# A three-stage decoder layer on one core: the opening written out per engine, with the fold transfers moved from SyncE's DMA queue to ScalarE's

## The diff under test

The turns of the opening are taken out of the common `turn` and written out as `opening()` for each engine. The stores of a pair, the loads of pairs 2 to 7 and a new stream of 24 pieces of the matrices (512 KB each, three slots, for the magnitudes alone) are issued by ScalarE; SyncE keeps the repeated values and a second load of the matrices in 12 pieces of 1,024 KB over four slots. A pair's work on TensorE is cut in three parts that stand between the steps of front 0 and its scan. All three sums of magnitudes go through one matmul. In the quantization the rounding pass goes to ScalarE, and two passes stay on VectorE.

```diff
     def around(lo, jobs):
         return [(lo + j % 4, *name) for j, name in enumerate(jobs)]
-    return [("pair", NPAIR // 2, around(4, pair)), ("weight", 3, around(4, weight)), ("front", NCH, front),
+    return [("pair", NPAIR // 2, around(4, pair)), ("weight", 1, around(4, weight)), ("front", NCH, front),
             ("back", NCH - 1, around(4, cross + feed)), ("last_cross", 1, around(0, cross)),
             ("last_feed", 1, around(4, feed))]
...
         gst = [gv[:, u, :, :] for u in range(2)]
-        wraw = area(BK, 8192)
-        thirds = [(4352, 8192), (0, 2176), (2176, 4352)]
-        mags = area(BK + 8192, 1024)
-        S0 = BK + thirds[0][0]
+        NPIECE, PIECE = 12, 2048
+        raw = [area(BK + PIECE * i, PIECE) for i in (1, 0, 2, 3)]
+        NMAG, MAG = 24, 1024
+        stage = [area(BK + MAG * (1 + i), MAG) for i in range(3)]
+        S0 = BK + 4352
         krd = [area(S0 + 512 * u, 512).rearrange("p (b n) -> p b n", b=B) for u in range(2)]
         mp = [area(S0 + 1024 + 256 * u, 256).rearrange("p (h n) -> p h n", h=2) for u in range(2)]
         qtr = [area(S0 + 1536 + 512 * u, 512) for u in range(2)]
...
-            def load_matrix(m, parts):
-                for c in parts:
-                    lo, hi = thirds[c]
-                    if m > 0:
-                        sp.wait_ge(s["wq_done"], 3 * m - 2 + c)
-                    sp.dma_start(wraw[:, lo:hi], ffn[m, :, lo:hi]).then_inc(s["raw_in"], 16)
-            def ship(pair):
-                q, u = pair // 2, pair % 2
-                for a in range(4):
-                    sp.wait_ge(*read_out("pair", q, f"v{a // 2}{a % 2}", u))
-                    sp.dma_start(vd[2 * (a % 2):2 * (a % 2) + 2, 64 * (a // 2):64 * (a // 2) + 64, pair, :],
-                                 vst[u][:, a, :]).then_inc(s[f"v_out{u}"], 16)
-                sp.wait_ge(*read_out("pair", q, "g3", u))
-                if pair + 2 < NPAIR:
-                    sp.dma_start(ring[u], pairs[pair + 2]).then_inc(s[f"ring{u}_in"], 16)
-                if pair == NPAIR - 1:
-                    load_matrix(0, range(0, 1))
-                sp.dma_start(gd[:, pair, :, :].rearrange("b p n -> p b n"), gst[u]).then_inc(s[f"g_out{u}"], 16)
+            def load_piece(j):
+                if j == 0:
+                    sp.wait_ge(s["asum_done"], NMAG)
+                elif j == 1:
+                    sp.wait_ge(s["scanned"], 7)
+                elif j == 2:
+                    sp.wait_ge(*filled("pair", NPAIR // 2 - 1, "g3", 1))
+                elif j >= 4:
+                    sp.wait_ge(s["wlow"], j - 3)
+                c = PIECE * (j % 4)
+                sp.dma_start(raw[j % 4], ffn[j // 4, :, c:c + PIECE]).then_inc(s[f"raw_in{j % 4}"], 16)
...
+            def repeat_values(n, units):
                 for u in units:
                     m, vg = u // 4, u % 4
                     if u == 0:
-                        if after is not None:
-                            sp.wait_ge(*after)
                         sp.wait_ge(*read_out("front", n, "v", 1))
                     elif u == 1:
...
-                    for pair in range(4):
-                        ship(pair)
-                if ahead:
-                    repeat_values(number(ahead), range(0, 4), (s["asum_done"], 24) if quantize_now else None)
+                if ahead:
+                    repeat_values(number(ahead), range(0, 4))
                 if back:
                     b, h = back
                     sp.wait_ge(*read_out("back", k, "dn", 1))
                     sp.dma_start(out[b, C * h:C * h + C, :].rearrange("(i p) n -> p i n", p=P), xs[:, h, :, :]
                                  ).then_inc(s[f"y_out{h}"], 16)
-            steps(sp, turn)
+            def opening():
+                load_x(0, 1)
+                repeat_values(0, range(0, 7))
+                load_piece(0)
+                repeat_values(0, range(7, 8))
+                for j in range(1, 4):
+                    load_piece(j)
+                for u in range(2):
+                    sp.wait_ge(s[f"v_out{u}"], 64 * (NPAIR // 2))
+                    sp.wait_ge(s[f"g_out{u}"], 16 * (NPAIR // 2))
+                for j in range(4, NPIECE):
+                    load_piece(j)
+                load_g(0)
+                repeat_values(1, range(0, 4))
+            steps(sp, opening, turn)
             for h in range(2):
                 sp.wait_ge(s[f"y_out{h}"], 16 * B + 1)
...
-                pe.wait_ge(s["asum_done"], 8 * m + 8)
-                job = use("weight", m, "wsum")
+            def weight_total():
+                pe.wait_ge(s["asum_done"], NMAG)
+                job = use("weight", 0, "wsum")
                 pe.wait_ge(job.freed, job.before)
-                ps, done = job.bank, job.full
-                mm(ps[:, 0:8], onesn, asum, start=True, stop=True).then_inc(done, 1)
+                mm(job.bank[:, 0:NMAG], onesn, asum, start=True, stop=True).then_inc(job.full, 1)
...
+            def opening():
+                fold_in(0)
+                f_turn(0)
+                fold_v(0)
+                fold_g(0)
+                pe.wait_ge(s["pack_in"], 16)
+                f_low_rank(0)
+                fold_in(1)
+                mus(0, "w", "k")
+                mus(0, "v")
+                project(0, "w", ("w1",), ww1, 0, 1, GLO)
+                pe.wait_ge(s["pack2_in"], 16)
+                project(0, "k", ("k",), wk, 0, 2)
+                fold_v(1)
+                f_decay(0)
+                fold_g(1)
+                mus(0, "r")
+                fold_in(2)
+                pe.wait_ge(s["wv_centred"], 2 * KC)
+                for j in range(2):
+                    project(0, "v", ("v", j), wv, j, 2)
+                mus(0, "g")
+                project(0, "r", ("r",), wr, 0, 2)
+                for j in range(2):
+                    project(0, "g", ("g", j), wg, j, 2)
+                fold_v(2)
+                f_reduce(0, range(0, 1))
+                f_bonus(0)
+                fold_g(2)
+                fold_in(3)
+                for u in range(1, 5):
+                    f_reduce(0, range(u, u + 1))
+                    fold_v(u + 2)
+                    fold_g(u + 2)
+                    fold_in(u + 3)
+                f_reduce(0, range(5, 6))
+                fold_v(7)
+                f_reduce(0, range(6, 8))
+                f_var(0)
+                fold_g(7)
+                weight_total()
+                f_spread(0)
+                f_out(0)
+                f_turn(1)
+                f_low_rank(1)
+                mus(1, "w", "k")
+                mus(1, "v")
+                project(1, "w", ("w1",), ww1, 0, 1, GLO)
+                project(1, "k", ("k",), wk, 0, 2)
+                f_decay(1)
+                mus(1, "r")
+                for j in range(2):
+                    project(1, "v", ("v", j), wv, j, 2)
+                mus(1, "g")
+                project(1, "r", ("r",), wr, 0, 2)
+                for j in range(2):
+                    project(1, "g", ("g", j), wg, j, 2)
             pe.wait_ge(s["const_in"], 16)
             pe.wait_ge(s["gn2_done"], 2)
             pe.wait_ge(s["kv_done"], 1)
-            steps(pe, turn)
+            steps(pe, opening, turn)
...
-            def magnitudes(m):
-                act.wait_ge(s["raw_in"], 48 * m + 48)
-                for c in range(8):
-                    if c > 0:
-                        act.wait_ge(s["asum_done"], 8 * m + c)
-                    f(mags, wraw[:, 1024 * c:1024 * c + 1024], ACT.Abs, accum_out=asum[:, c:c + 1]
-                      ).then_inc(s["asum_done"], 1)
+            def refill(pair):
+                q, u = pair // 2, pair % 2
+                nc.scalar.dma_start(ring[u], pairs[pair + 2]).then_inc(s[f"ring{u}_in"], 16)
+            def ship_v(pair):
+                q, u = pair // 2, pair % 2
+                for a in range(4):
+                    act.wait_ge(*read_out("pair", q, f"v{a // 2}{a % 2}", u))
+                    nc.scalar.dma_start(vd[2 * (a % 2):2 * (a % 2) + 2, 64 * (a // 2):64 * (a // 2) + 64, pair, :],
+                                        vst[u][:, a, :]).then_inc(s[f"v_out{u}"], 16)
+            def ship_g(pair):
+                q, u = pair // 2, pair % 2
+                act.wait_ge(*read_out("pair", q, "g3", u))
+                nc.scalar.dma_start(gd[:, pair, :, :].rearrange("b p n -> p b n"), gst[u]).then_inc(s[f"g_out{u}"], 16)
+            def load_stage(j):
+                c = MAG * (j % 8)
+                nc.scalar.dma_start(stage[j % 3], ffn[j // 8, :, c:c + MAG]).then_inc(s[f"stage_in{j % 3}"], 16)
+            def magnitudes(parts):
+                for j in parts:
+                    act.wait_ge(s[f"stage_in{j % 3}"], 16 * (j // 3) + 16)
+                    f(stage[j % 3], stage[j % 3], ACT.Abs, accum_out=asum[:, j:j + 1]).then_inc(s["asum_done"], 1)
+                    if j + 3 < NMAG:
+                        act.wait_ge(s["asum_done"], j + 1)
```

(259 more changed lines are left out.)

67 lines of the change are left out of this document (8 added, 59 removed).

## What the kernel has to compute

```python
# attn: five token-shifted mixes give r, w, k, v, g; 32 heads, keys of 8, values of 16
S = S * exp(-exp(w_t)) + k_t v_t^T            # a scan over the tokens of a batch
o_t = r_t (S_before + bonus * k_t v_t^T)      # then a norm per head, a gate by g, and Wo
# xattn: 16 heads over 64 context positions; its weights do not depend on x
scores = q_r k_r^T ; out = softmax(scores) kv w_kc_kv Wo^T
# ffn: three matrices of 512 x 2048 with ternary weights
wq   = clip(round(w / mean|w|), -1, 1)        # needs the mean of the whole matrix first
gate, up = act_quant(x) wq_gate, act_quant(x) wq_up
out  = act_quant(fwht(silu(gate) * up)) wq_down
```

## The kernel as it stood

| | before |
|---|---|
| time, median of 3 runs (lowest to highest) | 1449.1 us (1444.77 to 1452.68) |
| profiled execution: time, span | 1451.74 us, 1449.9 us |
| TensorE matmuls busy | 1127.7 us, 78% of the span |
| VectorE busy | 887.4 us, 61% |
| ScalarE busy | 548.8 us, 38% |
| GpSimd busy | 319.8 us, 22% |
| mean granted clock of TensorE | 0.885 of full speed |
| bytes moved by DMA | 126.70 MB |

### Its profile

One profiled execution on the slowest core, in us unless ns is written; L12 is line 12 of the kernel. 1 busy time (PEld: TensorE's weight loads), 2 busy tenths in 40 slices (PEclk: granted clock), 3 DMA queues, 4 the chain that ended last, 5 costly groups with the idle time before them and its releaser, 6 DMA issues.

```text
span 1449.9 us, 15383 instructions
## 1 busy us (share of the span) xinstructions
PE 1127.7 (78%) x5014; PEld 659.7 (45%) x5014; DVE 887.4 (61%) x1424; ACT 548.8 (38%) x1240; POOL 319.8 (22%) x200
## 2 busy tenths in 40 slices
PE   6992846147577998897989898979898899878665
PEld 3561423035234744573457345734573466335343
DVE  3440932166967686677567847774778576755353
ACT  2110112334242634363435344434444354454432
POOL 1011210003422142124212512151225213401000
PEclk9896876669789999899999999989999989999787
DMA  7444453336320062016101610251025104220000
GB/s 295 160 154 153 118 180 131 109 116 213 94 89 26 16 160 88 1 30 176 59 1 30 174 59 0 46 160 59 1 57 148 59 1 102 88 87 29 15 1 15
DMA packets 63609, 126.70 MB, mean 87 GB/s; under 512 B 5408, under 2 KB 38432, under 8 KB 59040
## 3 DMA queue, kind: packets, MB, share of 16 engines
q1 hardware_dynamic: 61504, 110.92, 24.8%
q10 hardware_dynamic: 2016, 14.68, 3.1%
HBM read 71.05 MB, written 20.97 MB: 63 GB/s over the span
## 4 chain that ended last, share of the span: by engine, by line
PE 41%; DVE 21%; issue 11%; DMA 8%; ACT 8%; SPq 6%; POOL 5%; DVEq 0%; ACTq 0%; POOLq 0%
PE bank L436 17%; PE bank L674 8%; DMA work<-work 4%; PE bank L720 4%; DMA wf<-in_pairs 3%; POOL work L1757 3%; SPq L339 3%; DVE work L1534 3%; DVE work L1410 3%; DVE work L1533 2%; PE bank L534 2%; ACT work L931 2%; SPq L371 2%; DVE work L1365 2%; DMA work<-in_ffn 2%
## 5 line engine op out<-in xcount | busy, mean ns | idle before, releaser
L436 PE MATMUL bank<-work,wp 128*128 128x256 f32 (+2 forms) x960 | 239.5, 407 | 28.9 <-DVE work L1365 14.6
L1410 DVE TENSOR_TENSOR_SCAN work<-bank,work 128x256 f32<-128x256 f32 x256 | 171.3, 733 | 85.5 <-POOL work L1757 80.8
L436 PEld LDWEIGHTS bank<-work,wp 128*128 128x128 f32 (+2 forms) x960 | 180.0, 192 | 82.7 <-issue 43.1
L1757 POOL TENSOR_TENSOR work<-work 128x1024 f32<-128x1024 f32 x64 | 153.1, 2397 | 261.9 <-DMA work<-work 261.9
L436 PE MATMUL bank<-wf,work 128*128 128x512 bf16 (+1 forms) x800 | 196.3, 400 | 11.9 <-issue 4.5
L1748 POOL TENSOR_TENSOR work<-work 128x512 f32<-128x512 f32 x64 | 75.5, 1200 | 400.0 <-DVE work L1365 400.0
L436 PEld LDWEIGHTS bank<-wf,work 128*128 128x128 bf16 (+1 forms) x800 | 81.6, 105 | 120.1 <-issue 26.1
L674 PE MATMUL bank<-gv,work 128*128 128x512 f32 x256 | 121.8, 621 | 0.0
L436 PE MATMUL bank<-gv,work 128*128 128x512 f32 x256 | 117.6, 603 | 1.1 <-ACT work L1028 0.8
L1037 ACT ACTIVATE work<-bank,st 128x64 f32<-128x64 f32 x256 | 76.4, 329 | 99.3 <-DVE st L1469 99.3
L594 PE MATMUL bank<-work,wp 128*32 128x256 f32 x512 | 45.8, 437 | 73.9 <-DVE work L1381 54.7
(11 more groups left out here) (143 smaller groups left out, 1550.9 us busy)
## 6 DMA issues: line engine op xcount, KB each, us to landing
work<-work SPq DMA_DIRECT2D x256, 128.0 KB, 2.5
gv<-g_scratch SPq DMA_DIRECT2D x16, 1024.0 KB, 7.5
wf<-in_pairs SPq DMA_DIRECT2D x8, 1792.0 KB, 17.6
gv<-v_scratch ACTq DMA_DIRECT2D x14, 1024.0 KB, 5.3
v_scratch<-wf SPq DMA_DIRECT2D x32, 256.0 KB
g_scratch<-gv SPq DMA_DIRECT2D x8, 1024.0 KB, 16.5
work<-in_ffn SPq DMA_DIRECT2D x6, 1088.0 KB, 5.1
work<-in_ffn SPq DMA_DIRECT2D x3, 1920.0 KB, 6.9
```

The lines of the kernel that those rows point to most:

```text
L436: last = mm(dst, l, r, start=(n == 0), stop=(n == len(pairs_) - 1), **kw)
L1410: last = v.tensor_tensor_scan(S[:, vv, 1:C + 1], decay.bank[:, C * m:C * m + C], vrep(n, u)[:, vv, :], S[:, vv, 0:1], ALU.mult, ALU.add)
L1757: g.tensor_tensor(kv, kv, kT[:, m, :].unsqueeze(1).to_broadcast([P, 4, C]), ALU.mult).then_inc(s["kv_ready"], 1)
```

## Measured

About level: a run takes 0.46% more time than it did.

The change made the kernel slightly slower: 1457.27 us against 1449.43 us of the kernel before, medians of 7 runs each, ratio 1.0046 with a 95% interval of 1.0026 to 1.0066. The profiled execution took 1455.08 us, with a span of 1453.3 us.

What follows compares the result with a forecast made beforehand. Where the change acts, a queue of transfers was taken to bound the kernel. The last pair would stay near 255 us and the following 139 us shrink to about 90 us, starting the scan near 345 instead of 397 us: 1400 us, range 1362 to 1435.

Steps and rivals of the forecast that it cites:

- the last pair ends near 255 us, as before: Opening: 240 us of issues on ScalarE's queue from about 20 us on, so the last pair ends near 255 us.
- issue times to 240 us: ScalarE's queue in the opening: eight pairs of stores 170 us, six loads 30 us, 24 streamed pieces 40 us.
- the load of 18.5 us: Before the loop: 4.2 MB of a matrix in 18.5 us, the basis for 40 us of streamed pieces.
- The step behind it: After the last pair: 139 us, from 258 to 397 us, shrink to about 90 us, so the scan starts near 345 us.
- the row at 397 us: Kernel before: taken as the first product of chunk 1's scan, expected near 345 us after the change.
- The strongest other side: Opening: ScalarE's blocked issues do not overlap its copies; pairs take 35 us or more, about 1475 us; slower given 0.08.
- its three terms (18.5, 15.2 and 15 us): After the last pair: matrix wait 18.5 us, quantization pass moved to ScalarE 15.2 us, later matrix and sum waits 15 us.
- the repeated values come sooner: Front 0: a queue of their own takes the repeated values' wait behind four pairs, until 122 us, off the path.

## Afterwards

### Why the prediction was wrong

The main cause: the change put the slow value stores of the fold on ScalarE's queue, where issuing them stops ScalarE's own program: its copies of the next pairs waited 92.9 us behind issues, in five times. The normalisation of chunk 1, the start of its front, came at 304.8 us in place of 247.3 us, and this loss of 57.4 us was more than the 49.0 us by which the stretch from there to the first product of the attention weights in the loop became shorter. With the stores issued by SyncE and everything else as changed, that start came at 268.2 us, 36.6 us sooner.

What makes the stores slow limits both kernels: they run on about 2 of the 16 DMA engines (share 0.14, 52 GB/s with nothing else in flight), 20 us per pair of heads. With each value store cut into two of 64 rows, the same bytes in the same places, the changed kernel took 1350.89 us and the unchanged one 1352.81 us, against 1457.27 and 1449.43 us with the stores as they were: about 100 us lie in the stores, and with them out of the way the change is worth nothing that can be measured.

- **The forecast of 1400 us, faster with a chance of 0.87, was wrong;** measured were 1457.27 us, 0.46% slower, above the range that ended at 1435 us and within the 0.5% to which 0.05 was given. That this lies so near the kernel before is luck: 57.4 us lost and 49.0 us gained nearly cancel.
- **The step that failed: the last pair ends near 255 us, as before.** The issue of the last value store ended at 288.8 us, against 258.1 us before. The prediction added up issue times to 240 us as if ScalarE's other work and the next pair's matmuls ran beside them. They ran in between: after each pair's stores came the next pair's copies. The issue times were even smaller than forecast (value stores 125.7 us for 170, loads 2.1 us for 30, streamed pieces 14.1 us for 40, and 26.1 us for the other stores, which the sum left out: 168 us in all), so some 100 us between the first store and the last are time in which ScalarE issued nothing. Two slips stand in the sum as well: 240 us from 20 us on end at 260 us, and the load of 18.5 us was not a matrix of 4.2 MB but its last part, 3,840 of 8,192 columns or 1.97 MB.
- **The step behind it failed for the same reason, a ScalarE held by its issues.** Forecast were 139 us from the last value store to the row at 397 us, going down to 90 us. That row was taken for the first product of chunk 1's scan but is the seventh; the first stood at 358.69 us. Between the same two marks the changed kernel took 405.87 - 288.84 = 117.0 us: 22 us less, not 49 us. While SyncE issued the stores, the normalisation of chunk 1 stood 10.7 us ahead of the end of the last issue; with ScalarE issuing, it stands 15.9 us behind it.
- **What the loss of 57.4 us is made of.** With the stores issued by SyncE, 36.6 us of it are gone, and the kernel took 1433.14 us, 0.84% below the kernel before on the same chip: as a whole, moving the stores to ScalarE cost about 19 us. With the streamed pieces cut to an eighth, in the load and in the sums, 18.1 us of it are gone, and the kernel took 1436.86 us: about 18 us for most of the second reading of the matrices with its sums. That fits the kernels with the stores cut in two, where the changed one starts chunk 1 still 19.3 us later. The intervals leave some 5 us either way on the two times, and the two were not tried together, so their sum is open.
- **The strongest other side named the mechanism.** It said that blocked issues might not overlap ScalarE's copies, with 35 us or more per pair, the last near 330 us, and 1475 us. From one pair's first copy to the next pair's it took 42, 42 and 55 us and then 24 to 33 us, 36.6 us on the mean; the last value store was issued some 40 us sooner than it said. It deserved far more than 0.08: the issue times on SyncE's queue already showed the hold, and there it stopped SyncE alone.
- **Taking the copies ahead of the stores did not help.** That kernel took 1465.07 us: the last pair's copies came 13 us earlier, but the issue of the last value store ended 8.4 us later.
- **Right: what comes after the start of chunk 1's front becomes shorter.** From its normalisation to the first attention product there were 158.6 us before and 109.6 us after. The sums are ready when the pairs end, and one pass of the quantization is on ScalarE. That the 49.0 us are also the size that the forecast took off is in part luck: its marks were others, none of its three terms (18.5, 15.2 and 15 us) was measured by itself, and with the stores cut in two this stretch differs by 18.2 us only (128.2 and 110.0 us).
- **Right, but lost again: the repeated values come sooner.** The first product of chunk 0's scan came at 121.52 us in place of 139.67 us, and then the scan was spread out between pairs that came late: its last product started at 235.51 us, and before the change its last two from 194.46 us on.

The Trainium skill, on the page "DMA: Bandwidth & Descriptors" (section "Why a DMA increments its semaphore by 16 and not by 1"), says that a transfer issued by SyncE or ScalarE uses the largest number of engines up to 16 that divides the slowest dimension of both of its patterns. The value store's slowest dimension in device memory is two batches, so by that rule it gets 2 engines; the trace agrees, with a share of 0.14 and 52 GB/s, and so does the cut into stores of 64 rows, where the share rose to 0.73 and a pair's issues took 5.0 to 6.7 us in place of 11.7 to 22.1 us. The same page (section "Issuing engines are not separate DMA queues") says that issuing from several engines only saves issue time; the runs agree that the queue made the stores no faster (51 GB/s at a share of 0.13 on SyncE's queue from 81 to 91 us of the kernel before, 52 GB/s at 0.14 on ScalarE's), and show that the choice of the issuing engine was worth 19 us here, because ScalarE had other work to do.

### What to carry to other kernels

A store that takes microseconds to issue is a store to look at before it is moved: a low share of the DMA engines in a stretch where it runs alone (0.14 here) points at the shape of the transfer and not at the queue, and a run with another shape settles it. Slow transfers on the queue of an engine that also computes stopped that engine's program here, at a cost of 19 us; so they are better issued by an engine that does not compute, and a sum of issue times has to be added in series to what the issuing engine does between them. Where a change moves the same work between two halves of a stage, time both halves by moments that both kernels have, and look up which instruction a mark is: a forecast and its measurement need the same marks.

### What the runs showed that was not expected

- Cutting a store of 256 KB into two of 128 KB, with twice as many issues, took the issue of all eight pairs' value stores from 125.7 to 42.6 us and the kernel from 1457 to 1351 us. No variant that kept the stores whole came within 80 us of that.
- TensorE's mean granted clock, between its levels of 1.2 and 2.4 GHz, was 0.77 of full speed in the first 406 us of the changed kernel, where its matmuls were busy for 246.59 us, and 0.87 in the first 311 us of the one with the stores cut in two, where they were busy for 238.98 us.
